# A decoder layer on one core: the mask flag and the jump moved ahead of the first maxima, the first masks read once, and the tail cut into eight stages of two tiles

## Chip, cores, metric

The kernel runs on one core of one Trainium2 chip. The metric is the device time of one execution in microseconds (us), lower is better. Engines: PE multiplies matrices into PSUM; DVE, ACT and POOL are the vector, scalar and GpSimd engines; SP only starts transfers (DMAs). Engines run side by side and wait for each other on semaphores.

## What is computed

```python
x = _layernorm(x + _L0_attn_ref(x, W_qkv, b_qkv, ln_w, ln_b))            # banded linear attention, span 64
x = _layernorm(x + _L0_xattn_ref(ctx_1024, x, ctx_1024, mask, Wq, Wk, Wv, Wo, bo))
x = _layernorm(x + _L0_ffn_ref(x, router_w, correction_bias, up_w, down_w, shared_up_w, shared_down_w))

# cross attention: 16 heads of 16, 512 queries, 1601 keys, 4 batches
product = jnp.where(mask == 0, jnp.float32(-1e+20), product) / jnp.sqrt(hd)
out = jnp.einsum('bhqk,bkhd->bqhd', softmax(product), v).reshape(b, q_len, h * hd) @ Wo.T + bo

# mixture: 64 experts, 8 per token, and a shared expert
routed = sum over experts e of combine[:, e] * (relu2(x @ up_w[e]) @ down_w[e])
```

x is (4, 512, 256), ctx_1024 (4, 1601, 256), the mask (4, 1, 512, 1601) in int32, and in these inputs it is 1 everywhere.

## The kernel before

`attention` works on four batches z = 0 to 3 and `mixture` on all 2048 tokens (16 tiles of 128). Each engine runs its own written-out list of instructions, and these lists fix all order; nothing is scheduled at run time.

**Preparation.** A first block loads weights and inputs; it ends when every engine has come to its end, and SP there waits for ten weight transfers (`s_weights`). The second block begins with the steps of batch 0, in the order of `EARLY + LATE`, numbered by `NUMBER`: four "qk", two "v", two "band", two "o" (banded attention), eight "piece" (keys; PIECES counts ten with the two of the queries), two "x1T", two "piece", seven "vx". A piece is split by ACT, DVE and POOL into three bf16 parts (`act_second`, `pool_third`), stored by SP in k_dram or q_dram (`store_piece`, three transfers each), and read back by `load_group` as k_flat and q_aug for the first three of 16 groups (4 batches by 4 groups of 4 heads) once all stores have landed (`stores_done`).

**The mask is read twice.** ACT's `look` reads each of 16 mask tiles (128 x 1601 int32, 800 KB) from a ring of four buffers, `seen` (they lie in probs and v_aug), counts its zeros and issues the read of the tile four further on. `LOOK_AT` lists the steps after which ACT looks; what is left comes after the last step. From the counts PE and DVE make a flag in the step "flag". And SP loads each tile again into mask_sb, where POOL turns it into additive terms (`pool_mask`, into bias[z % 2]: spare for z = 0).

**First maxima and the jump.** `pe_max` and `dve_max` find the row maxima of group 0: 64 products of 96x401, each taken by a DVE reduction with the bias added. DVE makes three parts (`dve_max_parts`), PE turns them ("mr" steps), ACT copies them into q_aug. Then comes "flag", PE loads it into a register and jumps into one of two copies of `pe_attend`, with or without mask products. `pe_attend` runs over 208 tiles of keys (13 for each group): four score products, their exponentials on ACT, four weighted sums, and the steps and maxima of what comes next between them.

**Mixture.** Rows sorted by expert go through 96 pairs of blocks; their results are scattered into y_dram, eight rows of 256 for each token. The tail then loads y_dram in q = 0 to 3 stages of four tiles into y8 (in w_flat), after `scattered` has seen the last scatters. In each stage PE sums the eight rows and the base of one tile with 9 fp32 products against the identity, DVE adds those of three tiles, then makes the layer norm of the four (statistics, a power on POOL, four applications), and SP stores them.

Of the kernel before, what the change touches and what calls it, by code (L numbers as in the profile page):

```python
# [23 lines left out]
P = 128  # L24
# [100 lines left out]
LOOK_AT = range(6, 28, 3)  # L125
# [217 lines left out]
def attention(nc, ident, ident_bf, ps, arena, spare, qk, place, routing, g_scatter, k_dram, q_dram, x2_dram, xs_dram, x, xT, ctxT, mask,  # L343
              w_qkv, b_qkv, ln_w, ln_b, wqT, wkT, wvT, woT, bo, router_wT, correction):
    with ExitStack() as ctx:
        def sb(name, shape, dt=F32):
# [72 lines left out]
            "s_weights s_ident0 s_ident s_const s_ones s_x2_out s_zeroed "  # L419
# [5 lines left out]
        s_weights, s_ident0, s_ident, s_const, s_ones, s_x2_out, s_zeroed = (  # L425
            S[name] for name in "s_weights s_ident0 s_ident s_const s_ones s_x2_out s_zeroed".split())
# [380 lines left out]
        def load_mask(sp, z, t):  # L807
            if TT * z + t:
                sp.wait_ge(S["s_bias"], TT * z + t)
# [113 lines left out]
        def pe_attend(pe, masked):  # L923
            done, products = 0, iter(())
# [25 lines left out]
        with nc.Block(no_gpsimd_drain=True) as block:  # L950
            @block.sync
            def _(sp):
                load_xT(sp, 0)
                load_x(sp, 0)
                load_mask(sp, 0, 0)
                for dst, src in ((w_qkv_sb, w_qkv), (wk_sb, wkT), (wq_sb, wqT), (wv_sb, wvT), (wo_sb, woT)):
                    sp.dma_start(dst[:], src.rearrange("(c p) n -> p c n", p=P)).then_inc(s_weights, 16)
                with nc.allow_non_contiguous_dma(reason="512 bias values, once"):
                    sp.dma_start(qk_bias[:], b_qkv[0:2 * D].rearrange("(c p) -> p c", p=P)).then_inc(s_weights, 16)
                for dst, src in ((v_bias, b_qkv[2 * D:3 * D]), (lnw_sb, ln_w), (lnb_sb, ln_b), (bo_sb, bo)):  # L960
                    sp.dma_start(dst[:], src.rearrange("(a n) -> a n", a=1).to_broadcast([P, D])).then_inc(s_weights, 16)
                load_ctx(sp, 0)
                sp.wait_ge(s_weights, 16 * 10)
# [34 lines left out]
            def _(act):  # L998
                for m in range(len(seen)):
# [3 lines left out]
        with nc.Block(no_gpsimd_drain=True) as block:  # L1003
            @block.sync
            def _(sp):
                load_mask(sp, 0, 1)
                for i in range(PIECES):
                    store_piece(sp, 0, i)
                    if i == 5:
# [749 lines left out]
```

## Time and profile before

| | |
|---|---|
| median of 3 runs | 1492.91 us (1492.11 to 1498.88) |
| the profiled execution | 1488.96 us, span 1487.2 us |
| busy share of the span | PE 83%, DVE 62%, ACT 53%, POOL 34% |
| mean granted TensorE clock | 0.925 of full speed |
| DMA | 231.54 MB, mean 156 GB/s |

The profile is that of one execution. Times are counted from the start of the span. The kernel's stages in it: preparation until PE's first score product, attention, routing, the pairs of the mixture, and the tail, from the loads of y_dram to the end. An engine's busy share over the whole span says little about a stage: for each stage it is to be read who waits for whom.

### The profile page before, as it was taken

What the parts mean: (1) busy time and instruction counts of PE and PEld (TensorE: products, weight loads), DVE (VectorE), ACT (ScalarE), POOL (GpSimd) and SP (SyncE); (2) the same over time, 40 slices, a digit from 0 to 9 for tenths busy, and PEclk for the clock granted to TensorE, in tenths of its full rate; (3) what the DMA queues carried; (4) which work ended last, traced back from release to release, by engine and by line L of the source; (5) the groups of instructions that cost most, each with busy time, mean ns of one, the idle gap of its engine ahead of it and who ended that gap; (6) DMA issues with size and microseconds to landing.
All of it is one profiled execution on the core that took longest, in us unless ns stands there. A gap on an engine that the chain in (4) does not pass through costs nothing. (4 is left out here: it accounts for less than half of the span.)

```text
span 1487.2 us, 22577 instructions
## 1 busy us (share of the span) xinstructions
PE 1232.5 (83%) x6687; PEld 633.3 (43%) x6688; DVE 920.0 (62%) x3619; ACT 785.8 (53%) x1497; POOL 500.2 (34%) x429
## 2 busy tenths in 40 slices
PE   3548799999999999999999997798791889999933
PEld 1331243344333334333332341223470778888822
DVE  2308578776788776787778879970610445555447
ACT  1351456666666665666667654568230456666500
POOL 2522203130123210123210000277762467777720
PEclk9875799999999999999999997899795999999957
DMA  7598105233216503215502110144898997777475
GB/s 270 165 301 228 43 1 133 78 113 88 70 56 155 143 17 89 67 51 154 152 4 76 45 41 18 38 154 159 301 387 306 367 366 242 228 237 232 139 292 225
DMA packets 141625, 231.54 MB, mean 156 GB/s; under 512 B 22826, under 2 KB 121269, under 8 KB 139456
## 3 DMA queue, kind: packets, MB, share of 16 engines
q1 hardware_dynamic: 119472, 172.66, 37.5%
q0 software_dynamic: 17408, 42.00, 7.6%
q10 hardware_dynamic: 4624, 15.41, 3.1%
q8 instruction: 59, 0.97, 0.3%
q14 instruction: 62, 0.51, 0.1%
HBM read 143.00 MB, written 95.37 MB: 160 GB/s over the span
## 5 line engine op out<-in xcount | busy, mean ns | idle before, releaser
L1123 ACT ACTIVATE probs<-ps 128x512 f32<-128x512 f32 (+1 forms) x832 | 471.9, 602 | 275.7 <-PE ps L906 273.8
L859 PE MATMUL ps<-k_flat,q_aug 96*128 96x401 bf16 (+1 forms) x1024 | 333.2, 353 | 53.0 <-DVE mx L868 30.1
L868 DVE CUSTOM_DVE_ANT_0 ps<-ps,spare 128x401 f32<-128x401 f32 (+1 forms) x512 | 280.0, 604 | 128.3 <-PE ps L859 126.3
L906 PE MATMUL ps<-q_aug,k_flat 99*128 99x512 bf16 (+1 forms) x832 | 315.2, 389 | 38.1 <-ACT probs L1123 14.1
L868 DVE CUSTOM_DVE_ANT_0 ps<-ps,bias 128x401 f32<-128x401 f32 (+1 forms) x512 | 279.8, 604 | 85.7 <-PE ps L859 84.8
L859 PEld LDWEIGHTS ps<-k_flat,q_aug 96*128 96x128 bf16 x1024 | 100.8, 99 | 336.8 <-DVE mx L868 231.4
L1600 POOL DMA_INDIRECT y_dram<-qk,goals x192 | 190.7, 993 | 102.9 <-ACT qk L1575 58.2
L919 PE MATMUL ps<-probs,v_aug 128*17 128x512 f32 (+1 forms) x1664 | 223.3, 609 | 0.9 <-ACT probs L1123 0.5
L906 PEld LDWEIGHTS ps<-q_aug,k_flat 99*128 99x128 bf16 (+1 forms) x832 | 81.9, 100 | 174.2 <-ACT probs L1123 107.3
L868 DVE DVE_READ_ACCUMULATOR2_ANT mx<- 128x1 f32 x1024 | 143.9, 140 | 0.0
L1575 ACT ACTIVATE qk<-ps,weight 128x256 f32<-128x256 f32 x192 | 82.1, 470 | 107.5 <-PE ps L1482 89.5
L339 POOL DMA_INDIRECT xs_dram<-arena,place x96 | 92.5, 964 | 114.5 <-DVE place L310 85.2
L1666 DVE SCALAR_TENSOR_TENSOR spare<-columns,of_block,arena 128x64 f32<-128x64 f32 x384 | 86.4, 279 | 59.6 <-DMA arena<-xs_dram 59.6
L1676 DVE TENSOR_SCALAR spare<-ps 128x256 f32<-128x256 f32 x96 | 40.7, 424 | 123.2 <-PE ps L1465 119.0
L1465 PE MATMUL ps<-w_flat,spare 128*128 x768 | 104.9, 281 | 10.9 <-ACT spare L1566 5.7
L1482 PE MATMUL ps<-w_flat,spare 128*128 x384 | 102.5, 390 | 9.5 <-ACT spare L1582 9.4
L673 POOL TENSOR_TENSOR rstd<-ve,power 128x4 f32<-128x4 f32 x12 | 12.4, 1030 | 272.8 <-DVE ve L441 272.8
L1465 PEld LDWEIGHTS ps<-w_flat,spare 128*128 128x128 f32 x768 | 96.1, 197 | 12.5 <-issue 12.4
L694 POOL TENSOR_SCALAR spare<-arena 128x1601 bf16<-128x1601 int32 x8 | 45.0, 5631 | 160.4 <-DMA arena<-in_mask 138.8
L694 POOL TENSOR_SCALAR bias<-arena 128x1601 bf16<-128x1601 int32 x8 | 45.0, 5622 | 136.1 <-DVE mx L868 98.7
L1455 PE MATMUL ps<-ident,arena 128*128 128x128 f32 x384 | 59.7, 280 | 37.1 <-DMA arena<-xs_dram 37.1
L1566 ACT COPY spare<-ps 128x512 f32<-128x512 f32 x96 | 57.0, 593 | 40.1 <-PE ps L1455 40.1
(257 smaller groups left out, 1409.1 us busy)
## 6 DMA issues: line engine op xcount, KB each, us to landing
arena<-xs_dram SPq DMA_DIRECT2D x192, 192.0 KB
k_flat<-k_dram SPq DMA_DIRECT2D x16, 1200.8 KB, 8.5
w_flat<-y_dram SPq DMA_DIRECT2D x4, 4096.0 KB, 25.9
arena<-in_mask SPq DMA_DIRECT2D x16, 800.5 KB, 4.8
xs_dram<-no_row SPq DMA_DIRECT2D x64, 192.0 KB, 4.2
k_dram<-parts SPq DMA_DIRECT2D x24, 384.0 KB, 4.3
w_flat<-in_up_w SPq DMA_DIRECT2D x34, 256.0 KB, 7.9
w_flat<-in_down_w SPq DMA_DIRECT2D x17, 512.0 KB, 8.0
```

The costliest lines, as they stand in the source:

```text
L339: nc.gpsimd.indirect_dma_start(out=xs_dram, out_offset=bass.IndirectOffsetOnAxis(ap=idx[:, t, k:k + 1], axis=0), in_=rows[:, t, :], in_off ...
L694: nc.gpsimd.tensor_scalar(bias[z % 2][:, t, :], mask_sb[:], 0.0, MASKED, ALU.is_equal, ALU.mult).then_inc(S["s_bias"], 1)
L859: nc.tensor.matmul(ps[:, n % MAX_BANKS, 0:w], q_aug[0:ROWS, group % SLOTS, j, t * P:(t + 1) * P], k_aug[0:ROWS, group % SLOTS, j, c0:c0 + ...
L868: nc.vector.tensor_tensor_reduce(out=ps[:, n % MAX_BANKS, 0:w], in0=ps[:, n % MAX_BANKS, 0:w], in1=bias[z % 2][:, t, c0:c0 + w], scale=1.0 ...
L906: last = nc.tensor.matmul(ps[0:w, bk, :], k_aug[:, group % SLOTS, j, k * P:k * P + w], q_aug[:, group % SLOTS, j, :], start=not masked, st ...
L919: last = nc.tensor.matmul(ps[32 * j:32 * j + HD + 1, OUT_BANK, :], v_aug[group // NG % 2][0:KW[k], k, group % NG * GH + j, :], probs[0:KW[ ...
L1123: nc.scalar.activation(probs[0:KW[k], n % PRING, :], ps[0:KW[k], score_bank(n), :], ACT.Exp, scale=HD ** -0.5).then_inc(S["s_exp"], 1)
L1465: last = nc.tensor.matmul(ps[:, 2 + p % 2, u * P:(u + 1) * P], xTb[:, p % 2, (2 * u + c) * P:(2 * u + c + 1) * P], w_flat[:, bass.ds(at[2 ...
L1482: last = nc.tensor.matmul(ps[:, 6 + p % 2, u * D:(u + 1) * D], hTb[:, p % 2, u * P:(u + 1) * P], w_flat[:, bass.ds(at[2 * p + u] + D, D)], ...
L1575: nc.scalar.activation(yb[:, p % YRING, u, :], ps[:, 6 + p % 2, u * D:(u + 1) * D], ACT.Copy, scale=weight[:, b:b + 1]).then_inc(S["m_Y"], 1)
L1600: nc.gpsimd.indirect_dma_start(out=y_dram, out_offset=bass.IndirectOffsetOnAxis(ap=goals[:, n:n + 1], axis=0), in_=yb[:, p % YRING, u, :], ...
L1666: nc.vector.scalar_tensor_tensor(out=taken[:, i % 2, u, z, :], in0=columns[:], scalar=of_block[:, b:b + 1], in1=x_in[:, i % XRING, u, colu ...
```

## The change

Three parts. (1) In the first block SP loads w_qkv and the two qkv biases first, with a semaphore of their own (`s_weights0`), and the block ends on these three; ACT issues its four reads of the mask only after them. Later users wait for the other seven (`s_weights`). (2) POOL makes the bias of batch 0 from ACT's `seen` tiles, all four masks in a row and ahead of its other work; SP's four loads of these masks go, and ACT, before it reuses one of these four buffers, waits for POOL too. ACT looks at every second step from 4 on (12 times within the steps instead of 8). The flag step stands ahead of the maxima, and so does the jump; the 64 maxima of group 0 and the two "mr" steps go into `pe_attend`. (3) The tail has eight stages of two tiles: one summed by PE, one by DVE, and DVE applies the norm of a stage after the adds and statistics of the next one. Four PSUM banks alternate instead of two.

```diff
-    steps = [(-1, *step, 0) for step in EARLY + LATE] + [(-1, "mr", 0, 0), (-1, "mr", 1, 0), (-1, "flag", 0, 0)]
+    steps = [(-1, *step, 0) for step in EARLY + LATE] + [(-1, "flag", 0, 0), (-1, "mr", 0, 0), (-1, "mr", 1, 0)]
...
-LOOK_AT = range(6, 28, 3)
+LOOK_AT = range(4, 28, 2)
...
         def pool_mask(pool, z, t):
-            pool.wait_ge(S["s_mask"], 16 * (TT * z + t + 1))
-            nc.gpsimd.tensor_scalar(bias[z % 2][:, t, :], mask_sb[:], 0.0, MASKED,
+            if z:
+                pool.wait_ge(S["s_mask"], 16 * (TT * (z - 1) + t + 1))
+            else:
+                pool.wait_ge(s_seen[t], 16)
+            nc.gpsimd.tensor_scalar(bias[z % 2][:, t, :], mask_sb if z else seen[t], 0.0, MASKED,
                                     ALU.is_equal, ALU.mult).then_inc(S["s_bias"], 1)
...
         def pe_attend(pe, masked):
+            for n in range(GROUP_CHUNKS):
+                pe_max(pe, n)
+            for n in range(NUMBER["mr", 0, 0], NUMBER["mr", 1, 0] + 1):
+                for _ in pe_products(pe, n):
+                    pass
...
+                sp.dma_start(w_qkv_sb[:], w_qkv.rearrange("(c p) n -> p c n", p=P)).then_inc(s_weights0, 16)
...
+                sp.wait_ge(s_weights0, 16 * 3)
...
             def _(act):
+                act.wait_ge(s_weights0, 16 * 3)
                 for m in range(len(seen)):
                     act.dma_start(seen[m], mask[m * P:(m + 1) * P, :]).then_inc(s_seen[m], 16)
...
-                for n in range(NUMBER["mr", 0, 0]):
-                    for _ in pe_products(pe, n):
-                        pass
-                for n in range(GROUP_CHUNKS):
-                    pe_max(pe, n)
-                for n in range(NUMBER["mr", 0, 0], flag_step + 1):
+                for n in range(flag_step + 1):
+                    if STEPS[n][1:] == ("piece", 0, 0):
+                        pe.wait_ge(s_weights, 16 * 7)
...
                             act.wait_ge(S["s_zeros"], m + 1)
+                            if m < TT:
+                                act.wait_ge(S["s_bias"], m + 1)
...
-                pool_mask(pool, 0, 0)
+                for t in range(TT):
+                    pool_mask(pool, 0, t)
+                pool.wait_ge(s_weights, 16 * 7)
...
+                for q in range(STAGES):
+                    sp.dma_start(y8[:, 2 * q:2 * q + 2, :, :].rearrange("p t k d -> p (t k d)"),
+                                 y_dram.rearrange("(p n) d -> p (n d)", p=P)[:, q * 2 * K_TOP * D:(q + 1) * 2 * K_TOP * D]).then_inc(s_y8[q], 16)
...
+                for q in range(STAGES):
+                    t = 2 * q + 1
                     pe.wait_ge(s_y8[q], 16)
...
+                    if q >= 4:
+                        pe.wait_ge(S["m_final"], 2 * (q - 3))
...
+                for q in range(STAGES + 1):
+                    if q < STAGES:
+                        t = 2 * q
+                        dve.wait_ge(s_y8[q], 16)
+                        link(nc.vector.tensor_tensor(y8[:, t, 0:4, :], y8[:, t, 0:4, :], y8[:, t, 4:8, :], ALU.add))
+                        link(nc.vector.tensor_tensor(y8[:, t, 0:2, :], y8[:, t, 0:2, :], y8[:, t, 2:4, :], ALU.add))
+                        link(nc.vector.tensor_tensor(y8[:, t, 0, :], y8[:, t, 0, :], y8[:, t, 1, :], ALU.add))
+                        link(nc.vector.tensor_tensor(acc[:, t, :], acc[:, t, :], y8[:, t, 0, :], ALU.add))
+                        dve.wait_ge(S["m_total"], q + 1)
...
+                    if q:
+                        t = 2 * (q - 1)
+                        dve.wait_ge(S["m_rstd"], q)
```

On PE, between the last "vx" products (L545) and the first scores. Before, the last maxima of the 64, the "mr" transposes (L552), the flag's product (L555), the load of the flag and the jump, then the copy of `pe_attend` with mask products:

```order
L859 MATMUL ps<-k_flat,q_aug 128x398
L552 MATMUL ps<-ident_bf,m_parts 3x128 x16
L555 MATMUL ps<-zeros,ones_col 1x16
L1073 TENSOR_LOAD any_masked
L1073 ISA x2
L1074 COMPARE_AND_BRANCH
```

And of the change, from the last "vx" products on:

```order
L545 MATMUL ps<-wv_sb,arena 65x256 x2
L555 MATMUL ps<-zeros,ones_col 1x16
L1076 TENSOR_LOAD any_masked
L1076 ISA x2
L1077 COMPARE_AND_BRANCH
L862 MATMUL ps<-k_flat,q_aug 128x401 x3
L862 MATMUL ps<-k_flat,q_aug 128x398
```

The flag and the jump stood behind 64 maxima and 16 transposes; they stand ahead of both now.

On POOL, the first instructions of the second block: masks (L694, L697 in the change), the power of the layer norm (L673), the residual (L684), thirds of the pieces (L689). Before:

```order
L694 TENSOR_SCALAR spare<-arena 128x1601
L673 TENSOR_TENSOR rstd<-ve,power 128x4
L684 TENSOR_TENSOR qk<-qk,lnw_sb 128x1024
```

Of the change:

```order
L697 TENSOR_SCALAR spare<-probs 128x1601 x2
L697 TENSOR_SCALAR spare<-v_aug 128x1601 x2
L673 TENSOR_TENSOR rstd<-ve,power 128x4
L684 TENSOR_TENSOR qk<-qk,lnw_sb 128x1024
```

All four masks of batch 0 stand ahead of the first power; one of the later three stood between thirds before.

On DVE, the tail. Before, one of the four stages:

```order
L1688 TENSOR_TENSOR w_flat<-w_flat 128x3x1024
L1689 TENSOR_TENSOR w_flat<-w_flat 128x3x512
L1690 TENSOR_TENSOR w_flat<-w_flat 128x3x256
L1691 TENSOR_TENSOR hidden<-hidden,w_flat 128x768
L1695 BN_STATS stats_m<-hidden 128x6 x3
L1695 BN_STATS stats_m<-ps 128x6
L1699 BN_AGGR mv_m<-stats_m 128x2 x4
L1701 TENSOR_SCALAR ve_m<-mv_m 128x4
L1704 TENSOR_SCALAR hidden<-hidden,mv_m,rstd_m 128x256 x3
L1704 TENSOR_SCALAR hidden<-ps,mv_m,rstd_m 128x256
```

And of the change one of eight, of which the last two rows apply the norm of the stage before it:

```order
L1689 TENSOR_TENSOR w_flat<-w_flat 128x1024
L1690 TENSOR_TENSOR w_flat<-w_flat 128x512
L1691 TENSOR_TENSOR w_flat<-w_flat 128x256
L1692 TENSOR_TENSOR hidden<-hidden,w_flat 128x256
L1694 BN_STATS stats_m<-hidden 128x6
L1694 BN_STATS stats_m<-ps 128x6
L1695 BN_AGGR mv_m<-stats_m 128x2 x2
L1696 TENSOR_SCALAR ve_m<-mv_m 128x2
L1701 TENSOR_SCALAR hidden<-hidden,mv_m,rstd_m 128x256
L1701 TENSOR_SCALAR hidden<-ps,mv_m,rstd_m 128x256
```

DVE adds one tile of each two instead of three of each four, and no longer waits for POOL's power right behind the statistics.

## Rows read from the trace of the kernel before

**Rows 1.** The page: the span, and PE's granted clock in 40 slices

```profile
span 1487.2 us, 22577 instructions
...
PEclk9875799999999999999999997899795999999957
```

**Rows 2.** Timeline of PE, preparation: start, us, line, operation, count [idle before, releaser]

```profile
23.91 9.63 PE L492 MATMUL ps<-place,w_qkv_sb 128*128 128x512 f32 x16 [23.91 <-PEq L950]
...
76.56 5.48 PE L534 MATMUL ps<-place,wq_sb 128*128 128x512 f32 x8 [10.35 <-ACT place L645]
...
114.27 1.19 PE L859 MATMUL ps<-k_flat,q_aug 96*128 96x401 bf16 x3 [21.00 <-DMA q_aug<-q_dram]
```

**Rows 3.** Waits of SP's queue, 0 to 30 us: in total, times, longest

```profile
SPq L950 <- DMA bo_sb<-in_bo: 4.2, 1, 4.2
```

**Rows 4.** Timeline of DVE: end of the first block, end of the maxima

```profile
12.17 0.48 DVE L994 MEMSET ps<- 128x512 f32 x1
...
149.77 0.27 DVE L877 TENSOR_TENSOR m_two<-mx 128x32 f32<-128x32 f32 x1
```

**Rows 5.** Timeline of ACT and its queue, around the jump

```profile
127.03 1.54 ACT L1088 ACTIVATE bias<-v_aug 128x1601 bf16<-128x1601 int32 x1 [4.27 <-DMA v_aug<-in_mask]
...
154.27 1.00 ACT L656 COPY q_aug<-ps 3x1024 bf16<-3x1024 bf16 x1
```

**Rows 6.** Around the jump: DVE's flag, PE's first score

```profile
154.52 0.14 DVE L738 TENSOR_SCALAR any_masked<-most_zeros 1x1 int32<-1x1 f32 x1
...
159.80 1.03 PE L906 MATMUL ps<-q_aug,k_flat 99*128 99x512 bf16 x2 [5.62 <-issue]
```

**Rows 7.** Timeline of ACT: the first "o" copy

```profile
42.41 0.58 ACT L624 COPY qk<-ps 128x512 f32<-128x512 f32 x1 [6.62 <-PE ps L522]
```

**Rows 8.** Timeline of POOL: the first power, the second mask

```profile
46.86 1.04 POOL L673 TENSOR_TENSOR rstd<-ve,power 128x4 f32<-128x4 f32 x1 [17.26 <-DVE ve L441]
...
64.94 5.65 POOL L694 TENSOR_SCALAR spare<-arena 128x1601 bf16<-128x1601 int32 x1
```

**Rows 9.** Timeline of SP: stores of the query pieces, first load of group 0

```profile
86.58 4.91 SPq L830 DMA_DIRECT2D q_dram<-parts  x6
98.43 0.34 SPq L841 DMA_DIRECT2D k_flat<-k_dram  x1
```

**Rows 10.** Line L1092, ACT's 12 later mask reads: issue to landing

```profile
DMA to landing us min/median/max: 4.2/6.5/24.0
```

**Rows 11.** DMA queues from 104 to 135 us (q1 is SP's, q10 ACT's): packets, MB, share

```profile
q1 hardware_dynamic: 1044, 5.68, 71.0%
q10 hardware_dynamic: 418, 2.37, 30.2%
```

**Rows 12.** Line L1381, the four loads of y_dram: duration, first and last start; landing

```profile
L1381 SPq DMA_DIRECT2D w_flat<-y_dram x4: 332/426/532, 1424.3 to 1425.6; - x4
...
DMA to landing us min/median/max: 12.0/25.9/42.4
```

**Rows 13.** Timeline of the tail: DVE and POOL

```profile
1436.36 3.36 DVE L1688 TENSOR_TENSOR w_flat<-w_flat 128x3072 f32<-128x3072 f32 x1 [17.01 <-DMA w_flat<-y_dram]
...
1439.76 1.76 DVE L1689 TENSOR_TENSOR w_flat<-w_flat 128x1536 f32<-128x1536 f32 x1
...
1459.88 3.35 DVE L1688 TENSOR_TENSOR w_flat<-w_flat 128x3072 f32<-128x3072 f32 x1
...
1469.15 1.01 POOL L1606 TENSOR_TENSOR rstd_m<-ve_m,power_m 128x4 f32<-128x4 f32 x1 [10.73 <-DVE ve_m L1701]
1470.20 1.06 DVE L1704 TENSOR_SCALAR hidden<-hidden,mv_m,rstd_m 128x256 f32<-128x256 f32 x3 [1.12 <-POOL rstd_m L1606]
...
1471.62 3.35 DVE L1688 TENSOR_TENSOR w_flat<-w_flat 128x3072 f32<-128x3072 f32 x1
...
1482.91 0.54 DVE L1704 TENSOR_SCALAR hidden<-ps,mv_m,rstd_m 128x256 f32<-128x256 f32 x1
```

**Rows 14.** Windows of PE's first two tail stages: length, busy and count of PE, PEld, DVE, ACT, POOL, clock, DMA share, GB/s

```profile
1436.30:1443.40 7.10, 7.01 (x18) 5.36 (x18) 6.93 (x4) 0.00 (x0) 0.00 (x0) 0.59 1.03 443
1446.00:1451.70 5.70, 5.59 (x18) 4.40 (x18) 4.95 (x6) 0.00 (x0) 0.68 (x1) 0.74 1.07 460
```

More of the change, by code:

```diff
@@ L807, in load_mask @@
         def load_mask(sp, z, t):
-            if TT * z + t:
+            if z > 1 or t:
                 sp.wait_ge(S["s_bias"], TT * z + t)
@@ L952, in _ @@
             def _(sp):
+                sp.dma_start(w_qkv_sb[:], w_qkv.rearrange("(c p) n -> p c n", p=P)).then_inc(s_weights0, 16)
+                with nc.allow_non_contiguous_dma(reason="512 bias values, once"):
+                    sp.dma_start(qk_bias[:], b_qkv[0:2 * D].rearrange("(c p) -> p c", p=P)).then_inc(s_weights0, 16)
+                sp.dma_start(v_bias[:], b_qkv[2 * D:3 * D].rearrange("(a n) -> a n", a=1).to_broadcast([P, D])).then_inc(s_weights0, 16)
                 load_xT(sp, 0)
-                load_x(sp, 0)
[L955 to L963, printed above, removed]
+                for dst, src in ((wk_sb, wkT), (wq_sb, wqT), (wv_sb, wvT), (wo_sb, woT)):
+                    sp.dma_start(dst[:], src.rearrange("(c p) n -> p c n", p=P)).then_inc(s_weights, 16)
+                load_ctx(sp, 0)
+                for dst, src in ((lnw_sb, ln_w), (lnb_sb, ln_b), (bo_sb, bo)):
+                    sp.dma_start(dst[:], src.rearrange("(a n) -> a n", a=1).to_broadcast([P, D])).then_inc(s_weights, 16)
+                load_x(sp, 0)
+                sp.wait_ge(s_weights0, 16 * 3)
             @block.gpsimd
@@ L1146, in _ @@
                 pool_rsqrt(pool, "s_var", "s_rstd", 2)
-                for i in range(2, 4):
+                for i in range(2, PIECES):
                     pool_third(pool, 0, i)
-                pool_mask(pool, 0, 1)
-                for i in range(4, PIECES):
-                    pool_third(pool, 0, i)
-                pool_mask(pool, 0, 2)
-                pool_mask(pool, 0, 3)
                 pool_bo(pool, 0)
@@ L1212, in _ @@
                 dve_max_parts(dve, link, 0)
-                dve_step(dve, link, NUMBER["flag", 0, 0])
                 route = dve_route(dve, link)
@@ L1312, in mixture @@
         s_ss = [S["m_ss0"], S["m_ss1"]]
-        s_y8 = [S[f"m_y8{q}"] for q in range(4)]
+        s_y8 = [S[f"m_y8{q}"] for q in range(STAGES)]
         def scattered(engine, n):
@@ L1602, in _ @@
                                                  bounds_check=P * NT * K_TOP - 1, oob_is_err=False).then_inc(s_to[n % (2 * YRING)], 16)
-                for q in range(4):
+                for q in range(STAGES):
                     pool.wait_ge(S["m_var"], q + 1)
-                    nc.gpsimd.tensor_tensor(rstd[:, 4 * q:4 * q + 4], ve[:, 4 * q:4 * q + 4], power[:], ALU.pow).then_inc(S["m_rstd"], 1)
+                    nc.gpsimd.tensor_tensor(rstd[:, 2 * q:2 * q + 2], ve[:, 2 * q:2 * q + 2], power[:, 0:2], ALU.pow).then_inc(S["m_rstd"], 1)
             @block.vector
@@ L1708 @@
 SHARED = I_SHARED // I_MOE
+STAGES = NT // 2
 BLOCKS = 192
```

61 lines of the change are left out of this document (17 added, 44 removed).

## Prediction

> **What bounds the kernel now.** I read the page first, for the clock row. PE is at full clock nearly everywhere but in the fourth slice (about 112 to 149 us) and in the last [rows 1]. The change touches just these two ends, so the rest of the argument is two stages read by timelines. Attention, routing and the pairs keep their instructions; I cost them at nothing.
>
> Preparation is a chain. PE starts at 23.91 [rows 2], because the first block ends only when SP has seen its last weight; SP waits 4.2 us for it, until about 23.4 [rows 3]. DVE had been done with that block at 12.65 [rows 4]. Then come batch 0's steps, in which POOL, ACT and SP's stores set the pace: queries at 76.56 [rows 2], query stores issued from 86.58, and the first reload of group 0 at 98.43, when the last store has landed [rows 9]. That reload lands at 114.27, after 15.8 us, and PE had been idle for 21.0 us before [rows 2]. The 64 maxima take until 149.77, 35.5 us, or 0.55 each: DVE's pace. ACT's last "mr" copy ends at 155.27 [rows 5]. But PE's first score starts only at 159.80, with nothing to wait for that the profile shows [rows 6]: the flag was written at 154.66, and 5.1 us went into the register load, the jump and the first code behind it.
>
> The tail: four loads of 4 MB, issued from 1424.3, the first landing after 12.0 us and the last after 42.4 [rows 12]. DVE starts at 1436.36, and one of its stages takes 1471.62 - 1459.88 = 11.74 us [rows 13], more than the spacing of the landings, (42.4 - 12.0) / 3 = 10.1. So DVE sets the end, 1483.45, and 3.75 us follow until the span's end (the last store).
>
> **The first block.** The end on seven fewer weights costs nothing and is hidden by DVE's own work: block two can start at 12.65, and PE 0.5 us later, at 13.2. That is 10.7 us sooner. ACT's reads of the mask are issued some 6 to 8 us later than before, which lets w_qkv and xT land first; then four tiles, 3.3 MB, and SP's remaining 2.9 MB share the queues. Bound from below: no gain is lost. From above: SP has to get all 13 transfers issued before its wait, and it needed until 19 us before, behind full queues; then only 5 us are gained. I take 10.7, as about 2.4 MB has to move before, not 6.
>
> **The masks.** POOL makes four at 5.65 us each [rows 8], from about 13.5 (or from the first landing, near 14) to 36.5. Its first power was wanted at 46.86 [rows 8], now at about 36.2 plus the next item: just covered. Without that cover each us of delay in a landing would go straight into the chain, since the power, the residual and all thirds queue behind. A look now stands between the two "o" copies, of which the first was at 42.41 [rows 7]: a look is 1.54 us [rows 5] plus its read-out and issue, some 2 us, of which 1.1 was idle time before. So +1.0. The second mask, 5.65 us [rows 8], leaves the thirds (up to -5.65), two more looks stand between the pieces (+4, mostly in ACT's idle time), and three stores in flight with less other traffic land sooner. Bounds for these together: 0 and -7; I take -3.7, by the middle. The last query store then lands at 98.4 - 10.7 + 1.0 - 3.7 = 84 to 85, against 98.4.
>
> **Maxima and jump.** Two things must be there. (a) Group 0: issued at 85, it takes 15.8 us at most as before, and at least some 8 us with no mask reads beside it: 93 to 101. (b) The flag, which now needs all 16 looks. The twelfth look ends near 83.5 and issues the last read. Its landing takes 6.5 us by the median and 24.0 by the worst of twelve [rows 10], the worst ones beside the reloads; from 104 to 135 us ACT's queue moved 2.37 MB beside 5.68 of SP's [rows 11], 76 KB per us. Then a look (1.73), product and flag (1.2), and 5.1 for the jump. So maxima start between 83.5 + 6.5 + 8.0 = 98.0 and 83.5 + 24.0 + 8.0 = 115.5. At 85 some 1.2 MB of mask are left, so at about 100 KB per us, a little above the measured rate since only two reads are queued, the last look ends at 98, and the maxima start at 104. I take 103, that is -11.3 against 114.3, with the jump partly on the path.
>
> The Trainium skill, "DMA: Bandwidth & Descriptors", section "Queues, rings and completion order", says that a DMA engine takes turns between the queues with work, a packet at a time. By equal turns the two reads would be done some 4 us sooner and the maxima would start at 99; the trace shows 30% to 71% for the two queues [rows 11], so unequal shares, and the sum stays with the rate above.
>
> Behind the maxima the score products wait only for ACT's copies: 149.77 to 155.35 instead of to 159.80. That is -4.4. The maxima keep DVE's pace at either clock. Sum for the preparation: -15.7.
>
> The Trainium skill, "Runtime: NRT & Kernel Launch", section "Instruction fetch mechanics", says that a taken branch out of the fetched pages stalls until the target is fetched. It speaks against a free jump if the flag is last, and the 5.1 us here agree with it.
>
> **The tail.** Loads of 2 MB land from 1424.3 + 7.1 = 1431.4 on (half of the 9.9 us net of some 2 us of start), 4.9 us apart, the last near 1468 as before. DVE's adds: 3072 elements in 3.36 and 1536 in 1.76 [rows 13] make 1.04 ns an element and 0.16 us; one tile's 1024, 512, 256, 256 are 1.23 + 0.69 + 0.43 + 0.43 = 2.8, with gaps 2.9. The rest of a stage was 11.74 - 7.1 = 4.6 us for four tiles, with 1.3 of it waiting for POOL's power, 1.01 [rows 13]; for two tiles 1.7 plus 0.5 for fixed parts, 2.2. A stage is 5.15, eight are 41.2 instead of 47. PE's stage, 18 passes, takes 7.01 at clock 0.59 and 5.59 at 0.74 [rows 14]: the products are both 4.14, so 4.1 us at full clock and 8.3 at half. PE had been idle, so its first stage takes about 7.2, to 1438.6; later ones need 4.1 in 4.9 and stay ahead of DVE. DVE then: 1438.6 + 1.3 = 1439.9, seven stages of 5.15 make 1475.95, the last power and two applications 1.2 more: 1477.2 against 1483.45, so -6.3. Bounds: the last load at 1468 and PE behind it give at best 1476.3 (-7.2); gaps of 0.4 us more in each stage give -3.
>
> **Sum.** -15.7 - 6.3 = -22.0: span 1487.2 to 1465.2, execution 1488.96 to 1467.0. The profiled execution lies 3.95 us (0.26%) below the median of the three runs, so for the median 1492.9 - 22.0 = 1470.9.
>
> **Rivals.** Changes within 0.5% (7.5 us) can't be told from none.
> 1. The forecast, maxima from 98 to 108, PE warm in the tail: 60%.
> 2. The last look late, as the worst landing: maxima from 108 to 115.5. For it: 24.0 us [rows 10]. Against: most mask reads are done before the reloads now. 115.5 gives +1.2 - 4.4 - 6.3 = -9.5, 1483; 15%.
> 3. The first block ends only near 19 us, by SP's queue: 5.8 of the 10.7 lost, 1476.7; 8%.
> 4. PE's clock stays at half in the tail: in gaps of 1 us between stages it could fall. 8 x 8.3 = 66 us from 1431.4 is 1497.4, the end 3 us and a store later: +17, with -15.7 for the rest 1494. For it: 0.59 and 0.74 [rows 14]. Against: the first of these stages followed 17 us without data [rows 13], and the clock rose within both. No change, 12%.
> 5. Slower: the flag ahead of the maxima makes all of them wait for the mask reads. Before, the last look ended at 128.75 [rows 5], hidden behind the maxima. If it ended there again, the maxima would start at 128.75 + 6.3 = 135: +20.8 - 4.4 - 6.3 = +10.1, 1503. It decides from a last look at about 119 on. Against: looks are earlier and 3.2 MB of mask loads are gone; 5%.
>
> The Trainium skill's turns by packet would weaken rivals 2 and 5; what the trace bears out leaves them their chances.
>
> **Numbers.** Prediction 1470.9. Range: low by maxima at 97 and -7.2 in the tail, 1464, less 2 of scatter, 1462; high by rival 2 at its late end, 1483. It leaves out most of 4 and all of 5. Faster: 1, 2, 3 and a third of 4, 0.87; same 0.08; slower 0.05.
>
> **What would show it.** PE's first product at 13 (right) or 19 us; POOL's four masks without gaps from 14 to 37; the first reload of group 0 at 85; the last look before 98 and the jump's end within a few us of the reload's landing; first score 5.6 us behind the last maximum; DVE's tail stages 5.1 us apart, PE's clock at full from the second on. Wrong: a gap between masks on POOL, ACT late with piece copies because its looks wait for reads or for POOL, or PE's clock low in the tail.

## The result, and the profile after

| | before | change |
|---|---|---|
| median | 1495.89 us of 4 runs (1492.11 to 1498.91) | 1474.47 us of 4 runs (1471.84 to 1478.74) |
| the profiled execution | 1488.96 us, span 1487.2 us | 1472.73 us, span 1471.0 us |

The ratio is 0.9861, with a 95% interval of 0.9821 to 0.9900: 1.4% faster, some 21 us of 1495.9. The forecast was 22.0 less. The two profiled executions differ by only 16.2 us. Single executions scatter by more than the terms in question, so each term is read from the stage in which it arises:

| us | before | after | difference | forecast |
|---|---|---|---|---|
| PE's first product | 23.91 | 13.25 | -10.7 | -10.7 |
| first reload of group 0 issued | 98.43 | 94.29 | -4.1 | -13.4 to -14.4 |
| PE's first maximum | 114.27 | 106.25 | -8.0 | -11.3 |
| PE's first score | 159.80 | 145.56 | -14.2 | -15.7 |
| first score to first load of y_dram | 1264.5 | 1269.8 | +5.3 | 0 |
| first load of y_dram to the span's end | 62.9 | 55.6 | -7.3 | -6.3 |

Attention, routing and pairs, in which nothing was changed, took 5.3 us more here. The repeat e12 below shows that this is scatter. The other rows scatter too: the preparation of before has its first score at 159.80, 159.07 (e1) and 165.61 (e12), that of the change at 145.56, 144.33 (e2) and 146.06 (e11). So -14.2 is one pair of profiles, and these six leave anything from -13.0 to -21.3.

PE's timeline in the preparation, of the changed kernel (start, us, line, operation, count [idle before, releaser]), answers to [rows 2, 6]:

```profile
13.25 8.65 PE L492 MATMUL ps<-place,w_qkv_sb 128*128 128x512 f32 x16 [13.25 <-PEq L958]
...
70.32 5.69 PE L534 MATMUL ps<-place,wq_sb 128*128 128x512 f32 x8 [11.17 <-ACT place L645]
...
95.17 0.21 PE L555 MATMUL ps<-zeros,ones_col 128*1 128x16 f32 x2 [7.94 <-ACT bias L1091]
106.25 1.19 PE L862 MATMUL ps<-k_flat,q_aug 96*128 96x401 bf16 x3 [10.87 <-issue]
...
142.54 1.87 PE L552 MATMUL ps<-ident_bf,m_parts 128*3 128x128 bf16 x16 [2.47 <-DVE m_parts L886]
145.56 1.04 PE L909 MATMUL ps<-q_aug,k_flat 99*128 99x512 bf16 x2 [1.15 <-ACT q_aug L656]
```

The gain of 10.7 us at the first product has shrunk to 6.2 at the queries (76.56 before, 70.32 now). Ahead of the first maximum PE no longer waits for the reload, but sits for 10.87 us on "issue", that is, for nothing that the profile names: the jump.

Where 3.6 us went first: POOL's timeline and DVE's, changed kernel ([rows 8] is POOL before):

```profile
16.86 11.37 POOL L697 TENSOR_SCALAR spare<-probs 128x1601 bf16<-128x1601 int32 x2 [14.33 <-DMA probs<-in_mask]
28.32 11.31 POOL L697 TENSOR_SCALAR spare<-v_aug 128x1601 bf16<-128x1601 int32 x2
39.80 1.05 POOL L673 TENSOR_TENSOR rstd<-ve,power 128x4 f32<-128x4 f32 x1 [0.18 <-DVE ve L441]
```

```profile
36.86 2.78 DVE L441 TENSOR_SCALAR ve<-mv 128x4 f32<-128x4 f32 x1
```

The masks have no gap between them, but begin at 16.86, when the first tile has landed, instead of near 14, and end at 39.63. DVE's `ve`, an operation of 0.17 us in the profile of before, starts at 36.86 and ends at 39.64, together with POOL's mask. The power then comes at 39.80, against 46.86: 7.1 us sooner, not 10.7. DVE's wait cost it at most 0.2 us, since POOL itself was busy with masks until 39.63; what cost was their late start. The wait is as the Trainium skill has it, "SBUF — State Buffer", section "Who interferes with whom": DVE and GpSimd (POOL here) share one pair of ports, and the instruction that gets it holds it for its whole length, while the other engine waits. The trace agrees for this operation, which ends with the mask; e5 below has one that came free sooner.

SP's timeline, and what its queue waited for from 0 to 150 us (total, times, longest), changed kernel, beside [rows 9]:

```profile
79.05 4.96 SPq L833 DMA_DIRECT2D q_dram<-parts  x6
94.29 0.34 SPq L844 DMA_DIRECT2D k_flat<-k_dram  x1
```

```profile
SPq L838 <- DMA q_dram<-parts: 10.1, 1, 10.1
```

The stores are issued 7.5 us sooner, but from the end of the last issue to the reload it is now 94.29 - 84.01 = 10.3 us (10.1 of it SP's wait for the landing); before it was 98.43 - 91.49 = 6.9. The landings of the six stores and, below, of the eight tail loads (issue to landing):

```profile
L833 SPq DMA_DIRECT2D q_dram<-parts x6: 360/782/1462, 79.0 to 83.1; - x6
...
DMA to landing us min/median/max: 5.4/10.0/11.1
```

```profile
DMA to landing us min/median/max: 7.1/22.7/40.5
```

The tail of the changed kernel: PE's and DVE's timeline, against [rows 12, 13]:

```profile
1422.56 1.22 PE L1517 MATMUL ps<-hidden,ident 128*128 128x256 f32 x2 [11.95 <-DMA w_flat<-y_dram]
...
1448.43 0.70 PE L1517 MATMUL ps<-hidden,ident 128*128 128x256 f32 x2 [2.13 <-DMA w_flat<-y_dram]
...
1459.37 0.70 PE L1517 MATMUL ps<-hidden,ident 128*128 128x256 f32 x2 [2.04 <-DMA w_flat<-y_dram]
1459.90 5.30 PE L1519 MATMUL ps<-w_flat,ident 128*128 128x256 f32 x16
```

```profile
1434.52 1.22 DVE L1689 TENSOR_TENSOR w_flat<-w_flat 128x1024 f32<-128x1024 f32 x1
...
1439.34 1.21 DVE L1689 TENSOR_TENSOR w_flat<-w_flat 128x1024 f32<-128x1024 f32 x1
...
1467.79 0.54 DVE L1701 TENSOR_SCALAR hidden<-ps,mv_m,rstd_m 128x256 f32<-128x256 f32 x1
```

And windows of PE's first, sixth and last stage (length, busy and count of PE, PEld, DVE, ACT, POOL, clock, DMA share, GB/s), against [rows 14]:

```profile
1422.50:1428.30 5.80, 5.74 (x19) 4.76 (x20) 2.77 (x4) 0.00 (x0) 0.00 (x0) 0.69 1.04 446
1448.40:1452.80 4.40, 4.15 (x18) 3.34 (x18) 3.45 (x7) 0.00 (x0) 0.77 (x1) 1.00 0.99 421
1459.30:1465.30 6.00, 5.84 (x18) 4.49 (x18) 2.90 (x5) 0.00 (x0) 0.33 (x1) 0.72 0.29 99
```

A DVE stage is 4.82 us (1439.34 - 1434.52). DVE has idle time again, and PE waits for loads: the DMA sets the pace, at 421 to 446 GB/s. The last load lands 40.5 us after its issue. PE's last stage, behind 2.04 us of waiting, has a granted clock of 0.72, so it ran in part at the lower of the clock's two levels, and takes 5.84 instead of 4.15; the sixth, behind 2.13 us of waiting, kept 1.00. The span ends 2.7 us after DVE.

### The profile page after: what moved, and what is told of

Its sections match the earlier page's. It is cut to its first block and busy times, and to the rows that moved or that the text cites. A ratio compares the mean times of both kernels' runs of the same rounds, so it can differ in the third digit from the quotient of the medians.

```text
span 1471.0 us, 22762 instructions
## 1 busy us (share of the span) xinstructions
PE 1247.2 (85%) x6759; PEld 645.0 (44%) x6760; DVE 917.2 (62%) x3639; ACT 785.9 (53%) x1497; POOL 503.8 (34%) x433
## 5 line engine op out<-in xcount | busy, mean ns | idle before, releaser
L871 DVE CUSTOM_DVE_ANT_0 ps<-ps,spare 128x401 f32<-128x401 f32 (+1 forms) x512 | 280.0, 604 | 108.3 <-PE ps L862 106.7
L339 POOL DMA_INDIRECT xs_dram<-arena,place x96 | 92.5, 964 | 114.3 <-DVE place L310 85.2
L1483 PE MATMUL ps<-w_flat,spare 128*128 x384 | 103.5, 393 | 11.8 <-ACT spare L1583 11.7
L697 POOL TENSOR_SCALAR bias<-arena 128x1601 bf16<-128x1601 int32 x8 | 45.0, 5628 | 173.8 <-DMA arena<-in_mask 173.8
L1466 PEld LDWEIGHTS ps<-w_flat,spare 128*128 128x128 f32 x768 | 97.2, 198 | 14.6 <-issue 14.6
L673 POOL TENSOR_TENSOR rstd<-ve,power 128x4 f32<-128x4 f32 x12 | 12.4, 1030 | 263.7 <-DVE ve L441 263.7
L1567 ACT COPY spare<-ps 128x512 f32<-128x512 f32 x96 | 57.1, 595 | 40.5 <-PE ps L1456 40.5
L1483 PEld LDWEIGHTS ps<-w_flat,spare 128*128 128x128 f32 x384 | 67.0, 194 | 21.1 <-issue 15.2
```

The source lines that it names most:

```text
L339: nc.gpsimd.indirect_dma_start(out=xs_dram, out_offset=bass.IndirectOffsetOnAxis(ap=idx[:, t, k:k + 1], axis=0), in_=rows[:, t, :], in_off ...
L871: nc.vector.tensor_tensor_reduce(out=ps[:, n % MAX_BANKS, 0:w], in0=ps[:, n % MAX_BANKS, 0:w], in1=bias[z % 2][:, t, c0:c0 + w], scale=1.0 ...
L1466: last = nc.tensor.matmul(ps[:, 2 + p % 2, u * P:(u + 1) * P], xTb[:, p % 2, (2 * u + c) * P:(2 * u + c + 1) * P], w_flat[:, bass.ds(at[2 ...
L1483: last = nc.tensor.matmul(ps[:, 6 + p % 2, u * D:(u + 1) * D], hTb[:, p % 2, u * P:(u + 1) * P], w_flat[:, bass.ds(at[2 * p + u] + D, D)], ...
```

## Experiments

The theory: the change works through a first block that ends sooner, a flag step that is no longer behind the maxima, and shorter tail stages; what is missing of the forecast was lost to POOL's masks, to mask reads beside the stores, and to the jump. The rival for each place stands in what was expected. A median is given with its number of executions. e5 to e8 were executed once each, so they have a profile and no ratio; what they show has to be larger than the scatter between profiles of the same code.

**e1, the tail alone.** The kernel before with the tail of the change; its first line:

```diff
-                for q in range(4):
+                for q in range(STAGES):
```

> The kernel before with the eight-stage tail alone. Theory 1 (the parts add): from the issue of the first load of y_dram to the span's end 55.6 us instead of 62.9, total about -7 us, 0.995; preparation as before, first score at 159.8. Theory 2 (the pairs of the mixture became 4 to 5 us slower because of the change): if the tail's code did it, first score to first load of y_dram takes about 1270 us instead of 1264.5 and the total moves by only -2 us; if it is scatter, that stretch lies anywhere from 1262 to 1272 in this run and the next ones, with no tie to the part of the change that they hold.

Median 1488.16 us of 10, ratio 0.9941 (0.9913 to 0.9969); tail 53.7 us against 62.9: -9.2. The clock was full in all stages after the first.

**e2, the preparation alone.** The change with the four stages of before; one of the lines:

```diff
-                for q in range(STAGES):
+                for q in range(4):
```

> The whole change of the preparation with the old tail of four stages. Theory 1: first score at about 145.6 (-14.2), the tail again 62.9, total about -14 us, 0.991. Theory 2 (the pairs lose time when they start earlier): the stretch from first score to first load of y_dram is 5 us longer again and the total moves by -9 only.

Median 1479.01 of 4, ratio 0.9882 (0.9842 to 0.9922); first score at 144.3, tail 62.6. The two ratios' losses add up to 1.8%, against 1.4% (and, in e11, 1.9%) for both together: nothing is lost in putting them together that the intervals could show.

**e3, the first block alone.** Order of loads, `s_weights0` and ACT's later reads; masks, flag and jump as before. The line on which the block ends:

```diff
-                sp.wait_ge(s_weights, 16 * 10)
+                sp.wait_ge(s_weights0, 16 * 3)
```

> Only the new order of the loads of the first block and its earlier end; masks, flag and jump as before. PE starts at 13.25 instead of 23.91. Theory 1 (the chain of steps just moves with its start): first reload of group 0 issued 8 to 10 us sooner than 98.4, maxima 8 to 10 sooner, total -9, 0.994. Rival (POOL, ACT's looks and mask reads on the queues hold the chain further back, since these start later than before): first reload only 3 to 5 us sooner, total -4.

Median 1488.58 of 10, ratio 0.9922 (0.9889 to 0.9954). PE started at 14.3, but SP's timeline, with the landings of the six stores, and PE's row of the first maximum read

```profile
75.37 4.53 SPq L830 DMA_DIRECT2D q_dram<-parts  x6
99.35 0.34 SPq L841 DMA_DIRECT2D k_flat<-k_dram  x1
```

```profile
DMA to landing us min/median/max: 8.5/12.0/19.9
```

```profile
108.87 1.19 PE L859 MATMUL ps<-k_flat,q_aug 96*128 96x401 bf16 x3 [25.39 <-DMA q_aug<-q_dram]
```

Stores issued 11 us sooner did not bring the reload forward: it was issued at 99.35, against 98.43 (and 99.9 in e1, which has the preparation of before). The small stores landed late, while the DMA engines moved 415 GB/s (85 to 90 us), most of it ACT's mask reads. In this profile it is the store's landing that decides, not its issue. The first score came 3.0 us sooner all the same, since the reload then landed in 9.5 us instead of 15.8, and it would have been 5.7 us if DVE had not been held 3.8 us by a POOL mask (1.1 in the profile of before).

By the reload the rival was right, but the ten executions say otherwise: 0.9889 to 0.9954 is 7 to 17 us less, which holds theory 1's 9 and not the rival's 4. One profile is no measure here; three profiles of the preparation of before have this reload at 98.43, 99.85 (e1) and 108.61 (e12). Beside e2's 0.9842 to 0.9922, the earlier end of the first block may well be most of what the preparation gained: the two intervals overlap, so the share of the masks and of the flag isn't clear of noise.

**e4, the jump behind the maxima.** The flag step stays ahead.

```diff
         def pe_attend(pe, masked):
-            for n in range(GROUP_CHUNKS):
-                pe_max(pe, n)
...
+                for n in range(GROUP_CHUNKS):
+                    pe_max(pe, n)
+                for n in range(NUMBER["mr", 0, 0], NUMBER["mr", 1, 0] + 1):
```

> The change with the 64 maxima and the two mr steps back ahead of the jump (the flag step stays ahead of them). Maxima start when group 0 has landed, at about 103.5 instead of 106.25. Theory 1 (the jump is slow, 10.5 us, because its code is fetched beside the reloads): here the jump comes when the queues are quiet and takes 5 us as before; first score at 103.5 + 35.5 + about 5 + 5 = 149.5, so +4 us against the change, total about -17. Rival (the jump takes 10.5 us in the new layout of the code wherever it stands): first score at 154.5, +9.

PE's timeline:

```profile
94.46 0.21 PE L555 MATMUL ps<-zeros,ones_col 128*1 128x16 f32 x2 [7.78 <-ACT bias L1091]
102.31 1.16 PE L862 MATMUL ps<-k_flat,q_aug 96*128 96x401 bf16 x3 [7.64 <-DMA q_aug<-q_dram]
...
139.69 1.87 PE L552 MATMUL ps<-ident_bf,m_parts 128*3 128x128 bf16 x16 [3.57 <-DVE m_parts L886]
144.16 1.03 PE L909 MATMUL ps<-q_aug,k_flat 99*128 99x512 bf16 x2 [2.61 <-issue]
```

Neither theory's first score came: it is at 144.16. The first maximum now starts when the reload has landed, 9.2 us after its issue at 93.07. The jump, from the end of PE's transposes on, takes 2.61 us, and 1.1 of them lie under ACT's last copy (to 142.65). So a jump behind the maxima costs 1.5 us on the path, not 5, once the flag is known long before.

The first score is 1.4 us ahead of the change's, but that isn't the jump's doing: e2, with the change's preparation, has it at 144.33. From the reload's issue to the first score it takes 51.1 us here and 51.3, 51.1 and 51.1 in the change, e2 and e11. What the maxima gained by starting 2.7 us closer to the reload went to the jump (1.5) and to a POOL mask that held DVE for 1.1 (3.57 us of idle PE ahead of the transposes, 2.47 in the change). Median 1471.27 of 4, ratio 0.9833 (0.9787 to 0.9878), which overlaps the change's.

**e5, a quiet jump.** SP holds groups 1 and 2 and the loads behind them until the first maximum.

```diff
-                for group in range(SLOTS):
+                load_group(sp, 0)
+                sp.wait_ge(S["s_max"], 1)
+                for group in range(1, SLOTS):
```

> The change, with SP's loads behind group 0 (groups 1 and 2, xT, ctx and a mask) held back until PE has made its first maximum. From the flag to PE's first maximum it took 10.5 us in the change (95.8 to 106.25). Theory 1 (the fetch of the code behind the jump waits among the reloads' packets): with 1.6 MB in flight instead of 7.6 it takes 5 to 8 us, and the first maximum comes at 101 to 103. Rival (the fetch's time comes from how far the code lies, not from the traffic): 10.5 again, first maximum at 106.

PE's row of the first maximum, and below it the DMA queues from the flag to the first maximum, of e5 (96.7 to 103.2) and then of the change (94.2 to 106.2): packets, MB, share.

```profile
103.17 1.19 PE L862 MATMUL ps<-k_flat,q_aug 96*128 96x401 bf16 x3 [6.65 <-issue]
```

```profile
q1 hardware_dynamic: 161, 0.82, 51.3%
q8 instruction: 1, 0.02, 1.0%
```

```profile
q1 hardware_dynamic: 306, 2.67, 93.5%
q8 instruction: 1, 0.02, 0.7%
```

PE idles for 6.65 us instead of 10.87. In both windows one packet of the instruction queue comes, so code is fetched while PE stands. From the flag's writing to the first maximum the change takes 106.25 - 95.76 = 10.5 us, with the DMA engines 94% busy; e5 takes 103.17 - 96.89 = 6.3, at 52%. Narrow windows of the DMA queues say which part grew, the wait for that packet: it comes 7.4 us after the flag in the change and 3.6 in e5, and from it to PE's product it is 3.0 and 2.6.

The 2.6 us of e4 are not the same measure, though, and don't come from idle DMA engines: they start at PE's transposes, with the flag long known. Counted from the flag's writing the jump took 5.1 us in before with the engines 50% busy, and 5.4 in e12 with these queues from the flag (160.2) to the first score (165.7):

```profile
q10 hardware_dynamic: 144, 0.20, 9.9%
q8 instruction: 1, 0.02, 1.4%
```

In both the packet comes 2.6 us after the flag. So traffic up to half of the engines' time added at most 0.9 us (e5), and queued reloads added 4 to 5. In e4 and e9 the packet comes at the end of the transposes, 2.5 us ahead of the first score: the late jump hides the wait for the flag and for the code, not what follows. This agrees with the Trainium skill, "Runtime: NRT & Kernel Launch", section "Instruction fetch mechanics", by which a branch out of the fetched pages waits for a DMA. The first score came only at 147.0, for another cause; DVE's and POOL's rows of e5:

```profile
138.05 3.69 DVE L880 TENSOR_TENSOR m_two<-mx 128x32 f32<-128x32 f32 x1
```

```profile
137.57 5.61 POOL L697 TENSOR_SCALAR bias<-arena 128x1601 bf16<-128x1601 int32 x1 [4.63 <-DMA arena<-in_mask]
```

A mask of batch 1, begun half a us before it, held DVE's 0.19 us operation for 3.69, until 4.2 us after the mask's start and 1.4 before its end. With 1.1 us for the `TENSOR_SCALAR` behind it, which was held to the mask's end, this is the 4.6 us by which PE's transposes came later than in the change.

**e6, the first mask tile early.** ACT reads the first tile at once, and the other three after `s_weights0`.

```diff
-                act.wait_ge(s_weights0, 16 * 3)
                 for m in range(len(seen)):
+                    if m == 1:
+                        act.wait_ge(s_weights0, 16 * 3)
```

> The change, with ACT's read of the first mask tile issued at once, the other three after the three first transfers as in the change. Theory (POOL's masks start late by a landing, and all behind them with them): POOL's first mask at 13.3 instead of 16.9, the first power at 37.3 instead of 39.8, the first key store at 48.2 instead of 50.7, group 0's reload some 1 to 2.5 us sooner. Rival (this read delays w_qkv past DVE's end of the first block at 12.65): PE starts at 14 or later and nothing is gained.

POOL's timeline:

```profile
13.27 11.37 POOL L697 TENSOR_SCALAR spare<-probs 128x1601 bf16<-128x1601 int32 x2 [10.73 <-POOLq L958]
...
36.96 1.05 POOL L673 TENSOR_TENSOR rstd<-ve,power 128x4 f32<-128x4 f32 x1 [0.93 <-DVE ve L441]
```

The power comes 2.8 us sooner, the reload at 91.3 (-3.0), the first score at 143.1 (-2.5). PE still starts at 13.2. With e9 and e10, which have the same edit, the reload was issued at 91.3 to 92.5, against 92.7 to 95.0 in the five profiles with the change's code up to there (after, e2, e4, e5, e11). So the masks' start was on the path, and the edit is worth some 1.8 us between the means rather than 3.0.

**e7, narrow masks.** The last three mask tiles are read and counted over 401 of their 1601 columns only (this part of the mask is left out of the flag).

```diff
+                        w = 401 if m >= NT - 3 else S2
...
+                            w = 401 if m + len(seen) >= NT - 3 else S2
```

> The change, with ACT reading and counting only 401 of 1601 columns of the last three mask tiles, so the flag doesn't cover the rest of them. Theory (the query stores land late, 10.1 us after the last is issued, since the mask reads of 80 to 87 us stand beside them): the stores land in 6 to 7 us and the reload of group 0 is issued at 90 to 91 instead of 94.3; the last look ends near 91 instead of 95. Rival (the stores are slow by themselves): the reload stays at 93 to 94.3.

SP's timeline, and the stores' landings:

```profile
78.89 3.80 SPq L833 DMA_DIRECT2D q_dram<-parts  x6
88.95 0.34 SPq L844 DMA_DIRECT2D k_flat<-k_dram  x1
```

```profile
DMA to landing us min/median/max: 5.1/6.0/7.0
```

With three quarters of these reads gone the stores land after 6.0 us by the median (10.0 with them), and the reload is issued 5.3 us sooner. From the end of the last issue to the reload it is 6.3 us, against 8.5 to 11.8 in the eight profiles with the full reads there (after, e2, e4 to e6, e9 to e11): less than in any of them. The first score: 140.5, -5.1. It doesn't follow the reload, though: the flag, too, was written sooner, at 91.48 instead of 95.76, and the first maximum came 9.7 us behind it. In the six profiles in which PE jumps beside the reloads and no reload ends last (after, e2, e6, e7, e8, e11) it came 9.7 to 10.5 us behind the flag: there the flag and the jump set the maxima.

**e8, more looks early**, so that the last reads come before the query stores.

```diff
-LOOK_AT = range(4, 28, 2)
+LOOK_AT = (4, 6, 8, 10, 12, 13, 14, 15, 16, 18, 20, 22, 24)
```

> The change, with looks after steps 13 and 15 too, where ACT waited for DVE or for stores, so each later look comes two steps sooner (13 within the steps). Theory (reads are late because the looks are): the last read is issued at about 80 instead of 86.8, the last look ends near 90, and the reload of group 0 is issued at 91 to 93. Rival (the added looks push ACT's copies of the pieces back, and the stores with them): the first query store is issued later than 79.05 by 1 to 3 us and the reload stays at 94 or later.

A row of ACT's timeline, and the two of SP's:

```profile
68.27 0.58 ACT L629 CAST parts<-ps 128x512 bf16<-128x512 f32 x1 [4.87 <-DMA k_dram<-parts]
```

```profile
84.51 4.51 SPq L833 DMA_DIRECT2D q_dram<-parts  x6
95.37 0.34 SPq L844 DMA_DIRECT2D k_flat<-k_dram  x1
```

The rival was right, and its 1 to 3 us were too few: ACT waits 4.87 us for a key store, and the query stores are issued 5.5 us later. The first score is at 148.0. That the reads moved forward are what delays this key store is argued; the queues fit it, with 1.24 MB on ACT's from 60 to 69 us instead of the change's 0.83. From the first query store to the reload it moves less, 1.37 MB instead of 3.05, and these stores do land sooner, 6.4 us from the end of the last issue to the reload, much as in e7. But this gain is smaller than the loss ahead of it.

**e9, e10, e11**, on one chip: e4 and e6 together, e6 again, the change again.

> Two findings put together: the flag step ahead of the maxima but the jump behind them and the mr steps (as in the fourth run), and the first mask tile read at once (as in the sixth). Theory (both gains are in the preparation's chain and add up): reload of group 0 at about 91.3, first maximum when it has landed at 100.5 instead of 106.25, first score at 142.3 instead of 145.6. Against the kernel before 0.983 where the change has 0.986. Rival (the load of the flag and the jump cost several us behind the maxima, so they give back what the maxima gained): first score at 145 or later.

> The kernel of the sixth run once more, timed, beside the others on one chip: POOL's first mask at 13.3, reload of group 0 at 91.3, first score at 143.1 again if these are set by the code; total about 2.5 us below the change.

> The change itself once more, as a measure of scatter. Theory (the pairs of the mixture scatter by themselves): first score again at 145 to 146, but the stretch from there to the first load of y_dram differs from 1269.8 by up to 4 us; ratio near 0.986 within its interval. Rival (the 5 us of that stretch belong to the change): 1269 to 1271 again.

| | e9 | e10 | e11 (the change) |
|---|---|---|---|
| first reload, us | 91.7 | 92.5 | 95.0 |
| first maximum, us | 101.3 | 102.9 | 106.7 |
| first score, us | 142.9 | 143.5 | 146.1 |
| tail, us | 55.5 | 53.8 | 54.4 |
| median of 6, us | 1470.62 | 1470.01 | 1472.85 |
| ratio (95%) | 0.9794 (0.9754 to 0.9833) | 0.9793 (0.9752 to 0.9833) | 0.9811 (0.9772 to 0.9851) |

The first scores of both are some 3 us ahead of the change, but the times can't be told apart. e4's jump adds nothing to e6's gain that could be seen: 142.9 beside 143.1 (e6) and 143.5. In e9 the jump took 2.64 us again. In e10 the first maximum waited for the reload, which landed after the jump was through.

**e12, the kernel before again**, for a profile of its own.

> The kernel before itself, profiled once more. Theory (its first profile was a short one, by scatter in the attention's end and the pairs): the stretch from the first score to the first load of y_dram takes 1266 to 1271 us instead of 1264.5, near the 1265 to 1272 of the other kernels. Rival (the change made this stretch longer): 1264 to 1265 again. First score at 159 to 160 and a tail of 62.5 to 63 in both.

Median 1499.38 of 8 beside 1498.87, ratio 1.0016 (0.9978 to 1.0055); the profiled span was 1498.3 us, 11.1 more than the first one of the same kernel. SP's, DVE's and PE's rows:

```profile
87.03 4.51 SPq L830 DMA_DIRECT2D q_dram<-parts  x6
108.61 0.34 SPq L841 DMA_DIRECT2D k_flat<-k_dram  x1
```

```profile
153.71 3.98 DVE L883 TENSOR_TENSOR m_parts<-m_rest,m_parts 128x16 bf16<-128x16 f32 x1
```

```profile
165.61 1.04 PE L906 MATMUL ps<-q_aug,k_flat 99*128 99x512 bf16 x2 [5.91 <-issue]
```

The same code: the reload 10.2 us later (one store took 17.5 us to land), DVE held 3.8 us by a POOL mask, first score 5.8 later. From the first score to the first load of y_dram it took 1269.7, as the changed kernel did. Over all thirteen profiles after the first one this stretch lies between 1265.2 and 1271.6, with either kernel's preparation: the 5.3 us in the result's table belong to the first profile of before, which was a quick one.

## Why the prediction was right, point by point

- **Sum.** Right in size: -22.0 forecast, -21.4 between the first medians, and -27.7 between those of e11 (1472.85 against 1500.5). Part by part: the preparation -14.2 (forecast -15.7), the tail -7.3 to -9.2 (forecast -6.3). That the preparation came so near is in part luck, as the next points show: a jump 5.4 us dearer than forecast stands against a flag written 3.4 us sooner and 1.8 us more behind the maxima, and the stores, which landed 9.8 us late, were not on the path in the end.
- **First block, -10.7.** Right, 13.25. Rival 3 is out: PE's start never came later than 14.3 with this block.
- **"Its first power ... now at about 36.2 plus the next item: just covered".** Mis-sized: 39.80. The masks started 2.9 us later, at the landing of the first tile (e6), and DVE's small operation was held behind the last mask until 39.64, which the step had not thought of. But POOL was busy with that mask just as long, so the hold cost at most 0.2 us; in e6, where nothing held DVE, the power waited for it until 36.96.
- **"The last query store then lands ... 84 to 85".** The step that failed. It landed at 94.3. The forecast moved it by 13.4 us and it moved by 4.1. Of the missing 9.3 us, 5.9 arose before the stores, which were issued only 7.5 us sooner, and 3.4 at their landing, which took 10.3 us instead of 6.9. Some 2 to 3 us of the former are POOL's (e6, e9, e10), 4 to 6 us of the whole are the mask reads beside the stores (e7: 88.95 against 92.7 to 95.0); the rest stays open. "Three stores in flight with less other traffic land sooner" was wrong for the queries: ACT's last reads had moved right beside them.
- **Maxima at 103.** 106.25. This is where the path ran, and two of its terms were mis-sized, against each other: the last look ended at 95.03 instead of 98 and the flag was written at 95.76 instead of 98 + 1.2 = 99.2, and the jump, priced at the 5.1 us that it took with the DMA engines 50% busy, took 10.5 beside the reloads (e5). The reload itself, 9.8 us late, took only 9 to 10 us to land (9.2 in e4, 10.4 in e10), near the lower bound of 8; it was not what ended last, and so the failed step cost little.
- **Two misread rows.** The sum set turns by packet aside because ACT's queue had 30% to SP's 71% from 104 to 135 us [rows 11]. But that queue ran empty near 125 us. From 104 to 124, with work on both, the trace has 399 packets of ACT's beside 404 of SP's, 46% to 56%, so equal turns fit this trace, and they put the last look at 94, nearer to the measured 95.03 than the sum's 98. And the clock [rows 1] is not full outside of the fourth slice and the last: among others it has 5 tenths in the last slice but one and from 1115 to 1153 us, and 7 from 74 to 112 and from 149 to 186. No term of the sum hangs on it.
- **"-4.4" behind the maxima.** 145.56 - 106.25 = 39.3 against 45.5: -6.2. The jump is away (4.5 us of it stood behind ACT's last copy), which was the forecast. The rest is no gain of the change: 1.1 us in which DVE was held in the profile of before and not here, and 0.6 in the maxima themselves. How much a POOL mask takes is chance from run to run (0, 1.1, 4.6, 3.8 us in after, before, e5, e12).
- **Is the jump's new place worth anything?** The forecast took the pair as one. e4 and e9 show that it isn't worth anything that could be seen: with the flag early and the jump behind the maxima, the first score is at 144.2 and 142.9, beside 144.3 to 146.1 and 143.1 to 143.5 with the jump ahead of them. So the gain is that of the flag's place.
- **Tail, -6.3.** Right in mechanism, 5.15 a stage forecast and 4.82 measured. The forecast's bound by the DMA, -7.2, was the nearer one, since DVE was no longer last. Rival 4 is out as a whole: no tail had more than three of its eight stages at a lowered clock. But its mechanism shows. Behind waits of 1.9 to 2.3 us the clock fell in some stages and not in others. Where it never fell behind the first stage (e1, e4, e6, e10), the tails are 53.7 to 54.0 us; where it fell in a middle stage alone (e5, e7, e11), 54.3 to 54.5; and where it fell in the last (after, e8, e9), 55.5 to 55.6, with 5.84 us for the stage instead of the 4.15 of e4's.
- **Rivals 2 and 5**, a last look that lands late: the flag was written between 91 and 99 us in all kernels with the new order.

Left open: from the first score product to the end of the last one attention took either 870.7 to 872.1 or 874.7 to 875.8 us, with no relation to the edits; the cause wasn't found. That moving POOL's masks off DVE's small operations gives 1 to 4 us wasn't tried.

## What to carry to other kernels

Price the landing of small stores, not their issue, when something waits for the last one: large reads on another queue beside them can eat a gain made ahead of them (e7), and moving the reads forward cost more elsewhere than it gained there (e8). A decision that every path waits for should be computed early, while the jump that uses it may stand late: then it costs 1.5 us on the path here (e4), where beside queued reloads it took 10. Before comparing two profiles, profile the same kernel twice and compare stage by stage: here one kernel's two profiles differed by 11 us, half of what the change was worth. And keep the medians beside the profile: for e3 they gave another answer.

## What the runs showed of the hardware

- A taken jump of PE, from the flag's writing to the first product behind it, took 5.1 us with the DMA engines 50% busy (before), 5.4 to 5.5 with them 42% busy (e1) and 10% busy (e3, e12), 6.3 at 52% (e5), and 9.7 to 10.5 beside the reloads (after, e2, e6, e7, e8, e11; 94% busy in after). In it one packet comes on the instruction queue: 2.6 us after the flag in before, e1, e3 and e12, 3.6 in e5, 6.7 to 7.4 beside the reloads; from it to the product it is 2.5 to 3.0 us in all. With the flag known long before, the jump took 2.6 us from PE's last transpose on (e4, e9).
- POOL's 5.6 us mask operations held DVE's small operations from SBUF to SBUF for 2.6 to 3.8 us (0.17 became 2.78, 0.19 became 3.69, 0.18 became 3.98), but not DVE's reductions out of PSUM with the bias, which kept 0.53 us each beside the same masks. The two `TENSOR_TENSOR`s of e5 and e12 came free 4.2 us after the mask's start, the `TENSOR_SCALAR`s of after, before, e4, e5 and e10 only at its end, 5.6 us after it.
- Issue to landing of the same six query stores: 4.4/6.8/7.6 us in one profile of the kernel before (minimum, median, maximum), 7.2/11.1/17.5 in the other.
